# Row maxima of two heads by one reduction and score exponentials of one bank each in a rotary attention

**Profile.** One profiled execution on the slowest core, in us unless ns is written; L12 is line 12 of the kernel. 1 busy time (PEld: TensorE's weight loads), 2 busy tenths in 40 slices (PEclk: granted clock), 3 DMA queues, 4 the chain that ended last, 5 costly groups with the idle time before them and its releaser, 6 DMA issues.

```text
span 2234.4 us, 33271 instructions
## 1 busy us (share of the span) xinstructions
PE 1830.4 (82%) x12898; PEld 820.4 (37%) x12898; DVE 1334.8 (60%) x2827; ACT 1341.7 (60%) x1332; POOL 33.5 (2%) x81
## 2 busy tenths in 40 slices
PE   4788568888888885694786669999999999998378
PEld 3576421111111254463464513333333333332356
DVE  5547530000000174566886688888888888882687
ACT  0103479999999832322574716666666666667256
POOL 2000000000000000010000000000000000000000
PEclk8768779999999987795897979999999999999589
DMA  1000000000000000001000000000000000000100
GB/s 50 0 1 14 1 0 1 1 1 1 1 1 1 1 5 0 1 2 38 1 1 6 0 0 1 1 1 1 1 1 1 1 1 1 1 1 1 38 1 19
DMA packets 10519, 11.04 MB, mean 5 GB/s; under 512 B 1984, under 2 KB 8480, under 8 KB 10400
## 3 DMA queue, kind: packets, MB, share of 16 engines
q1 hardware_dynamic: 10400, 9.36, 1.5%
HBM read 8.25 MB, written 1.05 MB: 4 GB/s over the span
## 4 chain that ended last, share of the span: by engine, by line
PE 56%; ACT 18%; DVE 14%; issue 11%; DMA 0%; DVEq 0%; ACTq 0%; SPq 0%
ACT BIG L1184 13%; PE banks L1071 11%; PE banks L1025 10%; PE banks L1052 10%; PE banks L960 3%; PE banks L630 2%; PE banks L944 2%; DVE BIG L1736 2%; PE banks L794 2%; PE banks L581 1%; DVE W4K L1908 1%; PE banks L998 1%; PE banks L879 1%; PE banks L746 1%; PE banks L883 1%
## 5 line engine op out<-in xcount | busy, mean ns | idle before, releaser
L1290 ACT ACTIVATE probs<-banks 128x1024 f32<-128x1024 f32 x512 | 496.3, 1021 | 265.1 <-PE banks L1052 264.5
L1892 DVE TENSOR_REDUCE W4K<-banks 128x1 f32<-128x512 f32 x944 | 590.3, 684 | 80.2 <-PE banks L1025 76.4
L1184 ACT ACTIVATE BIG<-banks 128x1536 f32<-128x1536 f32 x342 | 459.4, 1592 | 2.6 <-PE banks L658 2.5
L1025 PE MATMUL banks<-BIG 128*128 128x512 f16 x1024 | 350.1, 391 | 15.4 <-DVE W4K L1908 12.7
L1052 PE MATMUL banks<-BIG 128*128 128x512 f16 x1024 | 304.3, 380 | 4.0 <-DVE W4K L1917 2.5
L670 PE MATMUL banks<-BIG 128*32 128x512 f32 x2048 | 275.8, 611 | 6.0 <-DVE W4K L1577 5.6
L1071 PE MATMUL banks<-probs,W4K 128*32 128x512 f32 x2048 | 272.7, 605 | 0.4 <-ACT probs L1290 0.4
L1025 PEld LDWEIGHTS banks<-BIG 128*128 128x128 f16 x1024 | 80.6, 99 | 297.1 <-DVE W4K L1892 210.8
L658 PE MATMUL banks<-BIG 32*128 32x512 f16 x1024 | 134.3, 387 | 61.8 <-ACT BIG L1184 61.6
L1577 DVE COPY W4K<-banks 128x512 f32<-128x512 f32 x16 | 11.1, 692 | 268.0 <-PE banks L670 268.0
L1052 PEld LDWEIGHTS banks<-BIG 128*128 128x128 f16 x1024 | 97.4, 98 | 129.7 <-ACT probs L1290 22.2
(11 more groups left out here) (311 smaller groups left out, 2016.7 us busy)
## 6 DMA issues: line engine op xcount, KB each, us to landing
BIG<-in_m_w SPq DMA_DIRECT2D x2, 1024.0 KB, 5.6
BIG<-W4K SPq DMA_DIRECT2D x64, 1.0 KB
out<-X SPq DMA_DIRECT2D x1, 1024.0 KB, 5.1
a_proj<-in_a_proj SPq DMA_DIRECT2D x16, 1.0 KB
BIG<-in_f_B SPq DMA_DIRECT2D x1, 256.0 KB, 2.5
BIG<-in_f_A SPq DMA_DIRECT2D x1, 256.0 KB, 2.8
a_proj<-in_r_wr SPq DMA_DIRECT2D x1, 256.0 KB, 2.6
W4K<-in_r_br SPq DMA_DIRECT2D x1, 256.0 KB, 3.3
```

The source lines that it names most:

```text
L1025: return pe.matmul(bank, RQ[:, head, tile * P:(tile + 1) * P], RK[:, head, c * CT:(c + 1) * CT], start=True, stop=True)
L1184: act.activation(cprobs[:, m % CRING:m % CRING + w, :], banks[:, m % (2 * CW):m % (2 * CW) + w, :], ACT.Exp, scale=1.0 / (S_COS * S_COS * ...
L1290: act.activation(probs[:, kt % 2, 2 * half:2 * half + 2, :], banks[:, 2 * half:2 * half + 2, :], ACT.Exp, scale=1.0 / (S_ROT * S_ROT * (DH ...
L1892: dve.tensor_reduce(mxp[:, n // MCH % 2, n % MCH:n % MCH + 1], bank, AX, ALU.max).then_inc(ring_taken, 1)
```

**Timings so far.**

| what | value |
|---|---|
| measured time, median of three | 2232.42 us |
| profiled execution: own time, span | 2236.39 us, 2234.4 us |
| mean granted TensorE clock | 0.907 of full speed |
| busy over the span: TensorE, ScalarE, VectorE | 82%, 60%, 60% |
| busy from 1660 to 2000 us (340 us): TensorE, ScalarE, VectorE | 339.78, 232.13, 301.57 us, clock 1.00 |
| exponentials (L1290): first and last start | 1333.1 and 2053.5 us, 512 of 1021 ns |
| reduction of one bank (L1892) | 684 ns each, 944 in all |
| subtraction while stacking, 128x512 (L1860) and 128x128 (L1861) | 693 ns, 285 ns |

**Reference program.**

```python
q = (x @ Wq + bq).reshape(B, S, H, Dh)      # H = 16, Dh = 8
k = (x @ Wk + bk).reshape(B, S, H, Dh)
v = (x @ Wv + bv).reshape(B, S, H, Dh)
r = (x @ Wr + br).reshape(B, S, H, Dr)      # Dr = 32
q = jnp.concatenate([q, r], axis=-1)
k = jnp.concatenate([k, r], axis=-1)
scores = jnp.einsum('bqhd,bkhd->bhqk', q * scale, k)
attn = jax.nn.softmax(scores, axis=-1)
out = jnp.einsum('bhqk,bkhd->bqhd', attn, v).reshape(B, S, H * Dh)
return out @ Wo + bo
```

**Change tried.** The reductions take two heads at once: TensorE fills two neighbouring banks, and one VectorE instruction reduces both to two columns. The ring is two such pairs (banks 4 to 7) in place of three single banks. The scores for the exponentials now use banks 0 to 2 in turn, one exponential for each bank, and the value sums go to bank 3. The order of TensorE's work within a key tile is: pair, three scores, pair, one score, values. The stacks have another order of rows, and VectorE scales by `S_ROT` ahead of the stacking (with the bias) and not in it. All products still take all 128 rows.

```diff
--- before.py
+++ after.py
@@ -44,21 +46,27 @@
+MPR = MCH // 2
+LEAD = MPR // 4
+
+
+def pairs_at(i, kt):
+
+    first = MPR * (i + 1) + LEAD + 2 * kt
+    return [n if n < MPR * NB else None for n in (first, first + 1)]
+
+
+def pair_of(n):
+
+    b, r = divmod(n, MPR)
+    hp, r = divmod(r, TPC * NC)
+    return b, hp, r // NC, r % NC
+
+
+def first_units():
+
+    ahead = [(1, 2 * hp + k, t) for hp, t in ((0, 0), (0, 1)) for k in range(2)]
+    return [(0, j, t) for j in range(HG) for t in range(TPC)] + [None] + ahead


 def ring_turns():
@@ -1013,93 +1021,94 @@

             turn = 0

-            def ring_bank():
+            def ring_banks():

                 nonlocal turn
-                if turn >= RING:
-                    pe.wait_ge(ring_taken, turn - RING + 1)
+                if turn >= 2:
+                    pe.wait_ge(ring_taken, turn - 1)
                 turn += 1
-                return ps[5 + (turn - 1) % RING]
-
-            def max_scores(bank, head, tile, c):
-                return pe.matmul(bank, RQ[:, head, tile * P:(tile + 1) * P], RK[:, head, c * CT:(c + 1) * CT], start=True, stop=True)
+                return 4 + 2 * ((turn - 1) % 2)

...
+
+            def attend_scores(m):
+
+                if m >= HG * NT * NB:
+                    return
+                i, kt, j = m // (HG * NT), m // HG % NT, m % HG
+                if m % (HG * NT) == 0:
                     pe.wait_ge(mrow_ready, 16 * HG * (i + 1))
-                if i * 2 * NT + u >= 2:
-                    pe.wait_ge(rexp_done, i * 2 * NT + u - 1)
-                for j in range(2):
-                    head = i // NC * HG + 2 * (u % 2) + j
-                    mm = pe.matmul(ps[2 * (u % 2) + j], RK[:, head, u // 2 * P:(u // 2 + 1) * P],
-                                   RQ[:, head, i % NC * CT:(i % NC + 1) * CT], start=True, stop=True)
-                mm.then_inc(rscore_psum, 1)
-
-            def max_chunk(n):
+                if m >= 3:
+                    pe.wait_ge(rexp_done, m - 2)
+                head = i // NC * HG + j
+                pe.matmul(ps[m % 3], RK[:, head, kt * P:(kt + 1) * P], RQ[:, head, i % NC * CT:(i % NC + 1) * CT],
+                          start=True, stop=True).then_inc(rscore_psum, 1)
+
+            def max_pair(n):

                 if n is not None:
-                    b, j, t, c = chunk_of(n)
-                    bank = ring_bank()
-                    max_scores(bank, b // NC * HG + j, b % NC * TPC + t, c).then_inc(ring_psum, 1)
+                    b, hp, t, c = pair_of(n)
+                    bank, tile = ring_banks(), b % NC * TPC + t
+                    for k in range(2):
+                        rows, head = slice(0, P), b // NC * HG + 2 * hp + k
+                        mm = pe.matmul(ps[bank + k], RQ[rows, head, tile * P:(tile + 1) * P], RK[rows, head, c * CT:(c + 1) * CT],
+                                       start=True, stop=True)
+                    mm.then_inc(ring_psum, 1)

             def attend_values(i, kt):

-                pe.wait_ge(rexp_done, i * 2 * NT + 2 * kt + 2)
+                pe.wait_ge(rexp_done, HG * (i * NT + kt) + HG)
                 if kt == 0:
                     pe.wait_ge(vgrp_ready, i // NC + 1)
                     if i > 0:
                         pe.wait_ge(rosb_ready, i)
                 for j in range(HG):
-                    mm = pe.matmul(ps[4][32 * j:32 * j + 32, :], vgrp[:, kt, j, :], probs[:, kt % 2, j, :],
+                    mm = pe.matmul(ps[3][32 * j:32 * j + 32, :], vgrp[:, kt, j, :], probs[:, kt % 2, j, :],
                                    start=(kt == 0), stop=(kt == NT - 1))
                 mm.then_inc(rpv_psum, 1)

...
-            attend_scores(0, 0)
-            attend_scores(0, 1)
+            for m in range(3):
+                attend_scores(m)
             for i in range(NB):
                 for kt in range(NT):
-                    ahead = chunks_at(i, kt)
-                    last = kt == NT - 1
-                    if i < NB - 1 or not last:
-                        attend_scores(i + last, 0 if last else 2 * kt + 2)
-                    max_chunk(ahead[0])
-                    if i < NB - 1 or not last:
-                        attend_scores(i + last, 1 if last else 2 * kt + 3)
-                    max_chunk(ahead[1])
+                    ahead = pairs_at(i, kt)
+                    m = HG * (i * NT + kt) + 3
+                    max_pair(ahead[0])
+                    attend_scores(m)
+                    attend_scores(m + 1)
+                    attend_scores(m + 2)
+                    max_pair(ahead[1])
+                    attend_scores(m + 3)
                     attend_values(i, kt)
-                    max_chunk(ahead[2])
-                    max_chunk(ahead[3])
                     if kt == 2 and i > 0:
                         block_out(i - 1)
                     if kt == 12 and i < NB - 1:
-                        bank = ring_bank()
-                        max_rows(bank, i + 1).then_inc(ring_psum, 1)
+                        max_rows(ps[ring_banks()], i + 1).then_inc(ring_psum, 1)
             block_out(NB - 1)
             project_attention(3 * NC, r_wo[:, :], regrouped, 2 * NC)
             experts(7, 1)
@@ -1279,15 +1288,16 @@
                 act.wait_ge(rpv_psum, (i + 1) * NT)
                 if i > 0:
                     act.wait_ge(ring_psum, OT_TURN[i - 1] + 1)
-                act.activation(osb, ps[4], ACT.Copy).then_inc(rosb_ready, 1)
+                act.activation(osb, ps[3], ACT.Copy).then_inc(rosb_ready, 1)

             for i in range(NB):
                 for kt in range(NT):
                     if i * NT + kt >= 2:
                         act.wait_ge(rpv_psum, i * NT + kt - 1)
-                    for half in range(2):
-                        act.wait_ge(rscore_psum, i * 2 * NT + 2 * kt + half + 1)
-                        act.activation(probs[:, kt % 2, 2 * half:2 * half + 2, :], banks[:, 2 * half:2 * half + 2, :], ACT.Exp,
+                    for j in range(HG):
+                        m = HG * (i * NT + kt) + j
+                        act.wait_ge(rscore_psum, m + 1)
+                        act.activation(probs[:, kt % 2, j, :], ps[m % 3], ACT.Exp,
                                        scale=1.0 / (S_ROT * S_ROT * (DH + RD) ** 0.5)).then_inc(rexp_done, 1)
                     if kt == 0 and i > 0:
                         block_values(i - 1)
@@ -1832,50 +1842,71 @@
...
+            def take_scaled(c):
+
+                dve.wait_ge(qkv_psum, c + (NC * 3 + 1))
+                for j in range(2):
+                    steps.mark(dve.scalar_tensor_tensor(b4(qk[:, j, :]), b4(ps[2 + j]), S_ROT, rep(r_bqkv[:, j * D:(j + 1) * D], TPC),
+                                                        ALU.mult, ALU.add))
+                steps.mark(dve.tensor_tensor(vaug[:, bass.ds(c * TPC, TPC), :, 0:DH], ps[4].rearrange("p (t h d) -> p t h d", t=TPC, h=H),
+                                             rep(r_bqkv[:, 2 * D:3 * D], TPC).rearrange("p t (h d) -> p t h d", h=H), ALU.add))
+                steps.wait()
+
             front(6, 0)
             with dve.Fori(0, NC) as c:
                 steps.enter(c, 3 + 6 * TPC)
-                take_qkv(3, c, r_bqkv, vaug[:, bass.ds(c * TPC, TPC), :, :])
+                take_scaled(c)
                 front(6, c + 1)
                 dve.tensor_copy(scrap[:, :], nrm[:, 0:1]).then_inc(v_ready, 1)
                 for t in range(TPC):
                     rq, rk = rot_q[:, t % 2, :, :], rot_k[:, t % 2, :, :]
                     dve.wait_ge(r_psum, c * TPC + (t + 1))
-                    dve.tensor_tensor(rr, ps[5 + t % 2], r_br, ALU.add).then_inc(r_taken, 1)
+                    dve.scalar_tensor_tensor(rr, ps[5 + t % 2], S_ROT, r_br, ALU.mult, ALU.add).then_inc(r_taken, 1)
                     dve.wait_ge(r_taken, c * TPC + (t + 1 + 2))

                     dve.wait_ge(rT_psum, c * (4 * TPC) + (4 * t + 4))
                     r3 = rr.rearrange("p (h w) -> p h w", w=RD)
-                    steps.mark(dve.tensor_scalar(rq[:, :, 0:2 * R].rearrange("p h (a w) -> p h a w", a=2),
-                                                 r3.unsqueeze(2).broadcast_to([P, H, 2, RD]), S_ROT, None, ALU.mult))
                     q3 = qk[:, 0, t * P:(t + 1) * P].rearrange("p (h d) -> p h d", d=DH)
                     k3 = qk[:, 1, t * P:(t + 1) * P].rearrange("p (h d) -> p h d", d=DH)
-                    steps.mark(dve.tensor_scalar(rq[:, :, Q0:Q0 + 2 * DH].rearrange("p h (a w) -> p h a w", a=2),
-                                                 q3.unsqueeze(2).broadcast_to([P, H, 2, DH]), S_ROT, None, ALU.mult))
-                    steps.done(dve.tensor_scalar(rk[:, :, Q0:Q0 + 3 * DH].rearrange("p h (a w) -> p h a w", a=3)[:, :, 0:3:2, :],
-                                                 k3.unsqueeze(2).broadcast_to([P, H, 2, DH]), S_ROT, None, ALU.mult))
```

(116 more changed lines are left out.)

**Predicted.** TensorE alone was taken to set the pace in the key-tile loop. Fourth-score waits 35 us, shorter ring 5, stacking 5 and last key tiles 3 gave about +45 us; taking a little less, it predicted 2270 us, 80% range 2238 to 2296.

**After the run.** Run time went up by 0.57%.

The change made the kernel slower: 2245.56 us against 2231.67 us, a ratio of 1.0057 with a 95% interval of 1.0041 to 1.0073. The prediction was 2270 us, in a range from 2238 to 2296 us, with slower as the likeliest case; the direction was right and the size was not.

A forecast was written before the change was run, and what follows sets the result against it.

The forecast's parts named there:

- TensorE sets the pace and the savings lie off the path: Loop over key tiles: TensorE's unchanged work fills 2.83 us per key tile, so savings on VectorE shorten nothing.
- The double reduction: VectorE in the key-tile loop: a reduction of two banks should take about 1.2 us, 2.4 in place of 2.5.
- the fourth score waits 0.15 us for the first exponential in 236 key tiles, 35 us: Key-tile loop: the fourth score's reused bank is ready at 1.68 us, where TensorE arrives at 1.52; 35 us in all.
- The two hand-overs: Within the fourth score's wait: 0.11 us until ScalarE starts, and near 0.15 us for semaphore and unhidden weight load.
- the last 20 key tiles cost 3 us, bound by ScalarE: End of the key-tile loop: ScalarE sets the pace in the last 20 key tiles, adding 3 us.
- the turns of the shorter ring cost 5 us: Key-tile loop: turns of the shorter ring for block outputs and maxima add about 5 us.
- slower stacking costs 5 us: Stacking on VectorE: two more 128x512 operations for each token tile, partly hidden, add 5 us.

**Why the prediction was right in direction and wrong in size.**

**The main cause, as measured.** The changed kernel gives the scores for the exponentials three banks, where they had four, so they run three quarters of a key tile ahead of the values and not a whole one. In the last 20 of 256 key tiles, where no products for maxima are left to fill TensorE's time, this makes a loop of waits: values 1.00 us, first score 0.34, its exponential 0.61, fourth score (into the bank just freed) 0.39, with the hand-overs 2.40 us for a key tile where it was 2.12. At the start of 14 blocks the copy of the finished sums comes 0.26 us too late for the first values. With a fourth bank in the last 19 key tiles alone the kernel took 2236.94 us in place of 2244.64; with the copy moved ahead of the fourth exponential alone 2240.0 us; with both 2233.57 us, beside 2231.86 us before the change. The two edits give back 11.1 of 12.8 us, and the loop over key tiles, 722.0 us before and 731.9 us in the changed kernel, takes 721.5 us with them. About 0.9 us of that are more than was lost: the last 20 key tiles took 42.5 us before, 48.5 us changed and 41.7 us with both edits, since four single exponentials (1.97 us for a key tile) are quicker there than two pairs had been (2.12 us).

**That TensorE sets the pace and the savings lie off the path: right.** A usual key tile takes 2.83 us before and after, to the hundredth. The double reduction takes 1.22 us, as forecast, and the key tile is no shorter for it.

**That the fourth score waits 0.15 us for the first exponential in 236 key tiles, 35 us: wrong, and this is the step that failed.** The fourth score goes into the bank of the first and must wait until ScalarE has emptied it. That wait is real, but its terms were too large, and it was priced where TensorE had other work. The first score starts 0.44 us into the turn, as forecast; from there to the start of its exponential it is 0.42 us (forecast 0.49), the exponential lasts 0.60, and from the exponential's end to the weight load 0.05 us, with the product 0.01 us behind (forecast 0.15 together). The sum is 0.44 + 0.42 + 0.60 + 0.05 = 1.51 us, and TensorE arrives at 1.52: no stall at all, by a hundredth. The two hand-overs, 0.17 us of forecast too much, were read as 0.11 us from a row in which ScalarE had waited for the second of two products, and guessed for the way back.

**That the last 20 key tiles cost 3 us, bound by ScalarE: half the size, and for the wrong reason.** They cost 5.9 us (48.5 us in place of 42.5). Taking the products for the maxima out of the way leaves nothing between the first and the fourth score but the exponential, so the wait that costs nothing in the other 236 key tiles sets the pace there. The forecast counted four exponentials of 0.60 us as 2.40 us, but in a row they overlap: with one more bank the same key tiles took 1.97 us, so ScalarE was not the limit at 2.40.

**That the turns of the shorter ring cost 5 us: wrong.** In a block the ring of pairs cost 0.05 us behind the block output (3.31 us in place of 3.26) and saved 0.08 us behind the maxima (3.06 in place of 3.14). What was lost at the block boundaries, 0.22 us in a block, came from the copy, which the prediction did not mention: with the copy moved a block takes 45.97 us, where it took 46.01 before the change.

**That slower stacking costs 5 us: wrong.** From the first rotary product to the first product for the maxima VectorE was busy for 76.4 us in place of 68.2, but the stretch took 98.1 us in four of the five traces of the changed stacking, where it was 98.3 before. In the fifth, the first trace of the changed kernel, it took 100.0 us at a granted clock of 0.88, where the others had 0.91. The longer work on VectorE was hidden.

Without the 35 us the terms of the forecast add up to 13 us, close to the 12.8 us measured. That is luck: two of the three cost nothing, the third cost twice as much, and the copy was not among them.

**What stays open.** Of the 12.8 us some 3 us lie outside the loop. With both edits the kernel is still 1.7 us above the one before, in an interval that reaches from 0 to 4 us, although its loop is 0.5 us shorter. In its trace the stretch from the first product for the maxima to the first exponential takes 49.1 us in place of 48.3; in the first 3 us of it TensorE's granted clock was 0.50 (1.2 GHz) where it was 1.00 (2.4 GHz) before, and the first reduction starts 0.8 us later behind the first product. The stretch after the loop takes 0.6 us more (180.0 against 179.4 us); from 2055.0 to 2063.0 us, some 5 us behind the last values, the granted clock was 0.84, against 0.96 in the like stretch before (2059.7 to 2067.7). No run isolated these, and the rest is not located. The traces are compared by stages because the profiled execution before the change took 2236.39 us, 4.5 above the 2231.86: it reached the changed code 2.1 us later than the first trace of the changed kernel, and 3.3 to 4.5 us later than the other four.

**What to carry to other kernels.**

Count how far ahead a producer runs in units of the consumer's period before giving up a buffer: four banks to three was free where other products filled the time between reuse, and set the pace where they ran out. Price a new order in each stage on its own, the drained end and the boundaries between blocks first, since a wait hidden in the steady state comes out there. And where the engine that sets the pace keeps its work, as TensorE did here at 2.83 us, cheaper instructions on the others do not shorten the stage.

**What the runs showed of the hardware.**

Instructions of ScalarE that follow each other without a wait overlap by more than was expected. One exponential of 128x512 lasts 0.60 us and one of 128x1024 1.02 us. In a row those of 512 start 0.48 to 0.49 us apart, and four last 2.07 us from the first start to the last end, where two of 1024 last 1.94 us: splitting the exponentials cost 0.13 us for a key tile. One reduction over two neighbouring banks into two columns took 1.22 us, and two over one bank each, back to back, 1.29 us: little is saved for VectorE by the double one. And a score whose weights could only be loaded 0.01 us ahead of it still started in its place, while the two products behind the float32 values take 0.54 us where two elsewhere take 0.43.
